# Attention kernel: a row layout for the clip bounds, and another order of maxima, scores and passes

**Trace summary.** How to read it: one execution, slowest core, us unless ns; L and a number is a source line. 1 busy time by engine, 2 the same in 40 slices (tenths; PEclk the granted TensorE clock), 3 DMA queues, 4 the chain that set the end, 5 groups by cost and what they waited for, 6 DMA issues and landing times.

```text
span 1370.5 us, 29247 instructions
## 1 busy us (share of the span) xinstructions
PE 1130.8 (83%) x11485; PEld 764.2 (56%) x11489; DVE 846.7 (62%) x1550; ACT 719.9 (53%) x1366; POOL 378.0 (28%) x437
## 2 busy tenths in 40 slices
PE   7896979696969696969696969696798979897997
PEld 6674656464647464646464646453455545554655
DVE  7565666675758585858485858485656441366453
ACT  2122666565747474747475747474656454442432
POOL 5534334243434333334242433003000000021320
PEclk9897899898989898989798989898979578899999
DMA  7637545554454454545454453414343200000000
GB/s 231 209 101 218 131 90 157 108 148 109 134 107 138 102 147 102 154 97 151 90 156 106 140 112 112 99 49 78 87 130 63 72 14 27 1 1 1 3 1 31
DMA packets 136335, 137.20 MB, mean 100 GB/s; under 512 B 36967, under 2 KB 108522, under 8 KB 136170
## 3 DMA queue, kind: packets, MB, share of 16 engines
q1 hardware_dynamic: 130698, 128.85, 36.9%
q10 hardware_dynamic: 5472, 6.23, 1.7%
HBM read 97.20 MB, written 37.81 MB: 99 GB/s over the span
## 4 chain that ended last, share of the span: by engine, by line
PE 67%; issue 12%; DVE 10%; ACT 5%; SPq 3%; DMA 3%; ACTq 0%; POOLq 0%; DVEq 0%
PE acc L1816 19%; PE st L1784 15%; PE kps L1732 8%; PE mx L1770 8%; DVE mxp L1208 4%; PE misc L1770 4%; DVE free_k L1465 2%; ACT prob L1017 2%; DMA kst<-kscr 1%; PE setB L2075 1%; PE mx L1622 1%; PE acc L1627 1%; ACT prob L1104 1%; PE mx L1766 1%; DMA kscr<-o_sb 1%
## 5 line engine op out<-in xcount | busy, mean ns | idle before, releaser
L1208 DVE TENSOR_REDUCE mxp<-mx 128x1 f32<-128x512 f32 x709 | 465.6, 682 | 143.6 <-PE mx L1770 100.9
L1017 ACT ACTIVATE prob<-st 128x512 f32<-128x512 f32 x704 | 390.7, 597 | 228.6 <-PE st L1784 220.0
L1784 PE MATMUL st<-qst,kst 51*128 51x256 f32 x2048 | 357.5, 321 | 28.1 <-ACT prob L1017 16.3
L1784 PEld LDWEIGHTS st<-qst,kst 51*128 51x128 f32 x2048 | 275.7, 197 | 156.2 <-ACT prob L1017 80.1
L1816 PE MATMUL acc<-prob,v_raw 128*17 128x256 f32 x2816 | 205.2, 413 | 96.5 <-issue 95.8
L1770 PE MATMUL mx<-kst,qst 51*128 51x512 f32 x633 | 245.8, 442 | 15.6 <-DVE mxp L1208 13.5
L1208 DVE TENSOR_REDUCE mxp<-misc 128x1 f32<-128x512 f32 x315 | 214.9, 682 | 49.9 <-PE misc L1770 42.9
L1017 ACT ACTIVATE xn<-st 128x512 f32<-128x512 f32 x320 | 182.7, 597 | 104.6 <-PE st L1784 102.3
L1816 PEld LDWEIGHTS acc<-prob,v_raw 128*17 128x17 f32 x2816 | 68.3, 101 | 162.6 <-issue 110.2
L1770 PE MATMUL misc<-kst,qst 51*128 51x512 f32 x315 | 138.3, 439 | 10.7 <-DVE mxp L1208 6.6
L1770 PEld LDWEIGHTS mx<-kst,qst 51*128 51x128 f32 x633 | 113.6, 196 | 43.3 <-DVE mxp L1208 38.0
(11 more groups left out here) (426 smaller groups left out, 1296.8 us busy)
## 6 DMA issues: line engine op xcount, KB each, us to landing
kst<-kscr SPq DMA_DIRECT2D x240, 128.0 KB, 2.5
kscr<-kraw SPq DMA_DIRECT2D x100, 256.0 KB, 2.7
kst<-kscr SPq DMA_DIRECT2D x240, 64.0 KB, 2.6
ctx<-in_ctxT SPq DMA_DIRECT2D x93, 128.0 KB, 2.6
ctx<-in_ctxT SPq DMA_DIRECT2D x184, 64.0 KB, 2.5
low<-lscr SPq DMA_DIRECT2D x16, 512.0 KB
kscr<-prob SPq DMA_DIRECT2D x16, 256.0 KB, 3.8
kscr<-o_sb SPq DMA_DIRECT2D x12, 256.0 KB, 3.9
```

The source lines that it names most:

```text
L1017: act.activation(exps(unit_at(n)), st_bank("scores", unit_at(n))[:, :], ACT.Exp).then_inc(exp_done, 1)
L1208: dve.reduce_max(at, bank_of_max(n)[:, :], AX.X).then_inc(max_red, 1)
L1784: mm = pe.matmul(st_bank("scores", n)[:, h * T:(h + 1) * T], kst[row, j // 2, at:at + P], qst[row, 2 * (q % 3) + j // 2, :], start=True, s ...
```

**Timings so far.**

| what | before |
|---|---|
| median of three runs | 1363.15 us (1361.12 to 1364.47) |
| the profiled execution: time, span | 1372.27 us, 1370.5 us |
| busy share: PE, PEld, VectorE, ScalarE, GpSimd | 83%, 56%, 62%, 53%, 28% |
| chain that ended last | PE 67%, issue 12%, VectorE 10%, ScalarE 5% |
| granted clock of TensorE, 400 to 411 us / 411 to 422 us / 422 to 455 us | 0.58 / 0.96 / 1.00 |
| PE busy in the same three stretches | 2.47 of 11 us / 11.00 of 11 us / 32.33 of 33 us |
| granted clock, 1070 to 1080 us, 1080 to 1090 us, 1090 to 1100 us | 0.50, 0.50, 0.77 |
| one reduction of a maxima bank (VectorE) x1024 | 0.682 us |
| one copy of half a value chunk (VectorE) | 0.42 us |
| one exponential of a score bank (ScalarE) x1024 | 0.597 us |

**Task.**

```python
q = (query @ Wq + bq).reshape(B, Nq, H, D).transpose(0, 2, 1, 3)
k = (key_value @ Wk + bk).reshape(B, Nkv, H, D).transpose(0, 2, 1, 3)
v = (key_value @ Wv + bv).reshape(B, Nkv, H, D).transpose(0, 2, 1, 3)
attn = jnp.einsum('bhqd,bhkd->bhqk', q, k) * scale
attn = jnp.clip(attn, -CLAMP, CLAMP)                         # CLAMP = 10000
attn = jax.nn.softmax(attn, axis=-1)
x = jnp.einsum('bhqk,bhkd->bqhd', attn, v).reshape(B, Nq, Cq) @ Wo + bo
```

**Patch.** The eight bound columns `lowc` go into a 32-column tile; VectorE turns it in 32 x 32 blocks into `lowr` (at unit 62 of the step before), and `write_low` sends rows of 32 numbers in four transfers, where it sent 1024 single numbers in one. The zeroing of `qst` moves behind the branch on the flag, in the common branch behind the addition to `clip_done`. In a group, the fourth maxima matmul moves into the next group, behind the values, and scores and passes are interleaved singly. The sums of a step are finished at unit 6 instead of 7, ScalarE's half copies of keys and values come one unit later, and some semaphores are merged.

```diff
-                    sp.dma_start(lscr[q].rearrange("(j n p) -> p j n", j=4, n=QT), lowc[:, :, :]).then_inc(low_set, 16)
+                for n in range(4):
+                    sp.dma_start(lscr[q].rearrange("(r n c) -> n r c", n=4, c=32)[n],
+                                 lowr[32 * n:32 * n + 8, :]).then_inc(low_set, 16)
...
+            def zero_rows(q, clipped):
+
+                if q == 0 or q + 2 >= NQ:
+                    return
+                pool.wait_ge(st_ps, UQ * q)
+                pool.wait_ge(k_2, min(KLEAD + 4 * q, NCH))
+                pool.wait_ge(clip_done, UQ * q + clipped)
+                to = 2 * ((q + 2) % 3)
+                for r in (32, 96):
+                    pool.memset(qst[r:r + 3, to:to + 2, :].bitcast(F32), 0.0).then_inc(zero_set, 1)
+                pool.wait_ge(zero_set, 2 + 2 * q)
+
             for q in range(NQ):
                 pool.wait_ge(flag_set, q + 1)
                 clipping = pool.value_load(flag[0:1, 0:1])
-                if q > 0 and q + 2 < NQ:
-                    pool.wait_ge(st_ps, UQ * q)
-                    pool.wait_ge(k_2, min(KLEAD + 4 * q, NCH))
-                    pool.wait_ge(clip_done, UQ * q)
-                    to = 2 * ((q + 2) % 3)
-                    for r in (32, 96):
-                        pool.memset(qst[r:r + 3, to:to + 2, :].bitcast(F32), 0.0).then_inc(zero_set, 1)
-                    pool.wait_ge(zero_set, 2 + 2 * q)
                 with pool.If(clipping != 0):
...
                 with pool.Else():
                     pool.sem_inc(clip_step, 3 * UQ)
                     pool.sem_inc(clip_done, UQ)
+                    zero_rows(q, 0)
...
+            def turn_low(q):
+
+                dve.wait_ge(low_col, q + 1)
+                wait(dve, low_set, 80 * (q - 1) + 64)
+                dve.transpose(lowr[:, :], lowc[:, :]).then_inc(low_row, 1)
...
-                if t == 7 and q > 0:
+                if t == 6 and q > 0:
                     take_sums(q - 1)
                     normalise(q - 1)
                 if q + 1 < NQ:
                     shift_step(q + 1, t)
+                    if t == 62:
+                        turn_low(q + 1)
...
                     score_half(n, 1)
-                    next(some, None)
+                    if n and n - 1 + AHEAD < NU:
+                        max_unit(n - 1 + AHEAD)
                     if more:
                         max_unit(n + AHEAD)
                     next(some, None)
+                    score_half(n + 2, 0)
+                    next(some, None)
+                    score_half(n + 2, 1)
                     next(some, None)
                     if more:
                         max_unit(n + 1 + AHEAD)
                     next(some, None)
+                    next(some, None)
+                    score_half(n + 1, 0)
+                    next(some, None)
+                    score_half(n + 1, 1)
+                    next(some, None)
                     if more:
                         max_unit(n + 2 + AHEAD)
-                    for h in range(2):
-                        score_half(n + 2, h)
-                    for _ in range(2):
-                        next(some, None)
-                    if more:
-                        max_unit(n + 3 + AHEAD)
-                    for _ in range(3):
-                        next(some, None)
-                    for h in range(2):
-                        score_half(n + 1, h)
+                    next(some, None)
+                    next(some, None)
```

More of the change, by code:

```diff
@@ L132, in build @@
         identb = sb("identb", [P, P], BF16)
-        lowc = sb("lowc", [P, 4, QT])
+        lowc = sb("lowc", [P, 32])
+        lowr = sb("lowr", [P, 32])
         negclip = sb("negclip", [P, 1])
@@ L259, in build @@
             sem(n) for n in ("x_in", "x_rest_in", "w_in", "wv_in", "wq_in", "bo_in", "x_bias"))
-        consts, rest_set, bqs_set = sem("consts"), sem("rest_set"), sem("bqs_set")
+        consts, rest_set, weights_set = sem("consts"), sem("rest_set"), sem("weights_set")
         ln_st, ln_ag, ln_sq, ln_rc, ln_xn = (sem(f"ln_{n}") for n in ("stats", "aggr", "sqrt", "recip", "out"))
@@ L264, in build @@
         qscr_w, qst_in = sem("qscr_written"), sem("qst_in")
-        rows_set, w_lo_set, vcol_set, zero_set = sem("rows_set"), sem("w_lo_set"), sem("vcol_set"), sem("zero_set")
+        rows_set, low_row, vcol_set, zero_set = sem("rows_set"), sem("low_row"), sem("vcol_set"), sem("zero_set")
         ctx_in = [sem(f"ctx_in{n}") for n in range(4)]
@@ L352, in build @@
                 mx_users.append(("max", n + AHEAD))
-            if t == 7 and 0 < q < NQ - 1:
+            if t == 6 and 0 < q < NQ - 1:
                 mx_users.append(("finish", q - 1))
@@ L538, in write_low @@
             def write_low(q):
-                sp.wait_ge(low_col, q + 1)
-                with nc.allow_non_contiguous_dma("1024 bounds from columns to a row"):
-                    sp.dma_start(lscr[q].rearrange("(j n p) -> p j n", j=4, n=QT), lowc[:, :, :]).then_inc(low_set, 16)
+                sp.wait_ge(low_row, q + 1)
+                for n in range(4):
+                    sp.dma_start(lscr[q].rearrange("(r n c) -> n r c", n=4, c=32)[n],
+                                 lowr[32 * n:32 * n + 8, :]).then_inc(low_set, 16)
             def read_low(q):
-                sp.wait_ge(low_set, 32 * q + 16)
+                sp.wait_ge(low_set, 80 * q + 64)
                 wait(sp, clip_done, UQ * q)
@@ L566, in _ @@
             sp.wait_ge(q_ps, B)
-            load_padded(1, qz2[:, 0:4, :], 11)
+            load_padded(1, qz2[:, 0:4, :], 12)
             for half in (slice(0, C2), slice(C2, P)):
@@ L634, in _ @@
                         sp.wait_ge(q_ps, B)
-                        sp.wait_ge(w_lo_set, 3)
+                        sp.wait_ge(weights_set, 4)
                     if 0 <= 8 * (q - 2) + k < len(small):
@@ L763, in clip @@
                 pool.tensor_scalar(p, p, 1.0, None, ALU.min).then_inc(clip_step, 1)
-                pool.wait_ge(low_set, 32 * (q + 1))
+                pool.wait_ge(low_set, 80 * (q + 1))
                 pool.wait_ge(clip_step, 3 * n + 1)
@@ L786, in _ @@
                         clip(q * UQ + t)
+                        if t == 3:
+                            zero_rows(q, 4)
                         if t % 16 == 14 and k_job(q, t // 16 * 2) is not None:
@@ L880, in queries @@
             def queries(b):
-                act.wait_ge(bqs_set, 1)
+                act.wait_ge(weights_set, 1)
                 act.wait_ge(q_ps, b + 1)
@@ L934, in low_bound @@
                 act.wait_ge(m_clip, 2 * q + 1)
-                wait(act, low_set, 32 * q)
-                act.activation(lowc[:, :, :], shift[:, :, :], ACT.Exp, bias=negclip[:, :],
+                wait(act, low_row, q)
+                act.activation(lowc[:, 0:8], shift[:, :, :].rearrange("p j n -> p (j n)"), ACT.Exp, bias=negclip[:, :],
                                scale=-1.0).then_inc(low_col, 1)
@@ L955, in load_first @@
             def load_first(n):
-                act.wait_ge(rows_set, 8 if n < 4 else 10)
+                act.wait_ge(rows_set, 9 if n < 4 else 11)
                 act.wait_ge(*written(2 * n))
@@ L1019, in _ @@
                     save_acc(q - 1)
-                if t % 4 == 0:
+                if t % 4 == 1:
                     c = k_job(q, t // 8)
@@ L1164, in _ @@
             dve.memset(spad[:, :, :, :], 0.0).then_inc(rows_set, 1)
+            dve.memset(lowc[:, :], 0.0).then_inc(rows_set, 1)
             for r in (32, 96):
@@ L1303, in _ @@
             dve.wait_ge(wq_in, 32)
-            dve.tensor_scalar(bqs[:, :], bq[:, :], DH ** -0.5, None, ALU.mult).then_inc(bqs_set, 1)
+            dve.tensor_scalar(bqs[:, :], bq[:, :], DH ** -0.5, None, ALU.mult).then_inc(weights_set, 1)
             ones_rows(0, 4)
@@ L1327, in _ @@
                 shift_step(0, m - LD)
+            turn_low(0)
             dve.wait_ge(part_step, 3)
@@ L1332, in _ @@
             for raw, hi, lo in weights:
-                dve.tensor_tensor(lo, raw, hi.bitcast(F32), ALU.subtract).then_inc(w_lo_set, 1)
+                dve.tensor_tensor(lo, raw, hi.bitcast(F32), ALU.subtract).then_inc(weights_set, 1)
             def add_norm(k, banks):
@@ L1719, in passes @@
                     if i == 0:
-                        wait(pe, w_lo_set, 0 if split_at[q, k] else 3)
+                        wait(pe, weights_set, 0 if split_at[q, k] else 4)
                         pe.wait_ge(part_step, 3 + 2 * (split_at[q, k] + 1))
@@ L1756, in max_unit @@
                 q, m = n // UQ, n % UQ
+                if n == AHEAD:
+                    pe.wait_ge(qst_in, 256)
                 if m == 0:
@@ L1909, in _ @@
                 filling(f)
-            pe.wait_ge(rows_set, 10)
+            pe.wait_ge(rows_set, 11)
             for n in range(0, AHEAD, 2):
```

**After the run.** Change in run time: -13.5%.

| what | before | after |
|---|---|---|
| median | 1362.13 us (4 runs, 1352.80 to 1364.47) | 1177.59 us (4 runs, 1171.77 to 1178.45) |
| ratio | | 0.8647, 95% interval 0.8598 to 0.8697 |
| ratio once more, on another chip | 1353.93 us | 1179.92 us: 0.8721, interval 0.8690 to 0.8752 |
| span of the profiled execution | 1370.5 us | 1176.1 us |
| busy share: PE, VectorE, ScalarE, GpSimd | 83%, 62%, 53%, 28% | 91%, 71%, 60%, 32% |

The change takes 13.5% off the time. On a second chip seven of the thirteen runs of the kernel before, and four of the ten runs with the order alone, were slower ones, and the medians used for that chip are those of the others.

The account below looks back on a forecast made before the run. TensorE was taken as the bound within a step, with one stop a step; 1363 - 138 - 14 - 26 - 11 - 20 + 14 = 1168 us, said as 1160 for small first and last stops, range 1125 to 1195 us.

Parts of the forecast that it names:

- The bound and the stop: TensorE bounds a step at 3.17 us a group; its 13 stops at first values, 137.6 us, shrink to 1 us each.
- The main cause: At GpSimd's branch, silent 12.30 us: its code stands behind the transfer of 1024 single numbers on the same transfer engines.
- The branch taken earlier: On GpSimd: the branch is taken at the flag, some 4 us earlier, before the first values need it.
- Step 14: TensorE's 14.09 us wait for key blocks, queued behind the same kind of transfer, goes: 14 us.
- The clock behind the stops: TensorE's clock returns late after each stop: 2 us each, 26 us in all, plus 11 us behind step 14's stop.
- The new order of a group: In each group, moved fourth maximum and mixed passes and scores save 0.08 us, some 20 us over 240 groups.
- The sum: Whole kernel: 1363 - 138 - 14 - 26 - 11 - 20 + 14 = 1168 us, put at 1160 for small first and last stops.
- The strongest way to the other side: Branch's 12 us are its own and only move; shift chain stops TensorE 1 us more a step: 1378 us; slower 0.02.

**Why the prediction was right, and where its terms were off.**

**The bound and the stop.** The prediction said that TensorE is the bound inside a step and loses its time in one stop a step, at the first products of exponentials and values, which wait for GpSimd to pass its branch. That holds. From 200 to 1000 us TensorE was idle for 137.6 us ahead of those products before, in 13 stops; in the same stretch after, the waits there, for exponentials now, sum to 4.4 us. The prediction left 1 us of each stop; 0.8 us is left at the step measured (3.84 us between two products where a group takes 3.06).

**The main cause.** The transfer of 1024 single numbers to HBM, once a step, held up what was moved behind it, above all the code of GpSimd's branch; without it the branch is short. With the bounds alone turned and sent as rows, and everything else as before, the kernel took 1203.5 us (one run) against about 1333 us before, both on a second chip: 129 of the 150 us that the change without its new order gained there. GpSimd was silent for 12.30 us at its branch in the kernel before, for 12.29 us with the branch alone moved ahead, and for 3.38 us with the transfer alone changed. The traces show the late code: the last 8 KB packet of an instruction queue started 10.2 to 11.4 us into the silence in the kernel before, and 1.0 to 1.5 us into it with the transfer alone changed, and GpSimd went on 1.1 to 1.9 us behind the end of that packet in both. The packets name no engine; that they are GpSimd's is read from this distance. Why the DMA engines moved only 13 GB/s for 10.5 us behind the single numbers stays open. The Trainium skill, "Runtime: NRT & Kernel Launch", section on instruction fetch mechanics, says that a taken branch to a page outside the current window forces a DMA fetch before execution goes on; this trace agrees, with a code packet in each silence of 3.3 to 3.8 us in steps 1 to 11 of the kernel after. The Trainium skill, "DMA: Bandwidth & Descriptors", rules for kernel authors, says that a last dimension that is not contiguous lowers to one descriptor per element; this trace agrees, with 15,616 packets under 512 bytes fewer.

**The branch taken earlier.** The prediction had it start 4 us earlier and be done before the values need it. At the step measured it started 1.5 us earlier, from the last values of the step before it, as GpSimd first did work that stood ahead of the branch. Moving the zeroing alone gained 19 us, and about 21 us on top of the bounds (1203.5 to 1182.3 us); both rest on a single run. Alone, it left a stop of 8.2 us.

**Step 14.** The prediction put 14.09 us of waiting for key blocks down to the same transfer. That holds: with the bounds alone changed, TensorE no longer waited for key blocks, and in the changed kernel no wait for a DMA appears on it between 830 and 900 us. The last three steps and the tail gave 43 us, against 25 us counted for step 14 (14 for the wait, 11 for the clock). The rest holds the stops of steps 13 and 15 (5.42 and 3.47 us on the chain before), of which the first is also among the 13 stops, and the low clock behind them.

**The clock behind the stops.** The prediction took 2 us a stop, 26 us in all, and 11 us for step 14 as returned. Without the new order this term held: the granted clock between 200 and 900 us rose from 0.90 to 1.00, and a step went from 65.8 to 53.2 us, 12.6 us less, where the stop itself had taken 137.6 / 13 = 10.6; the 2.0 us between them are an estimate of what the clock gave back, as the two traces are of different chips. With the new order the clock rose only to 0.97, and to 0.95 on another chip. In step 14 TensorE ran at 0.51 again, from 876 to 892 us, where the kernel without the order, on another chip, kept 1.00.

**The new order of a group.** The prediction gave it 20 us, from groups 0.08 us shorter. The groups did shorten, by 0.10 us, from 3.17 to 3.07. This is the step that failed: a shorter group was not a shorter step. With and without the order the kernel took 1179.9 and 1180.1 us on one chip, and a step 53.8 and 53.5 us. The 16 groups of a step gain 1.6 us, and two things take it back. TensorE's wait for the flag that VectorE computes near the end of each step grew (20.4 against 9.5 us in 13 steps, 0.8 us each). And behind that wait the clock fell to 0.50 in 11 of 13 steps, against none without the order; at 0.50 values take 1.84 us, not 0.99, and scores 0.72 us, not 0.43. How much each took is not separated. On the kernel before, the order alone did gain 18 us (ratio 0.9866, 0.9792 to 0.9940), though its trace too has a stretch at 0.50 behind the flag that the kernel before lacks. Why it gained there and not here is not shown.

**The sum.** 1160 us forecast, 1177.6 measured. The miss of 18 us is close to the 20 us of the order: with that term at nothing the sum gives 1180 us. That the sizes match this well is partly luck: the two traces differ by 194.4 us, and the medians by 184.5.

**The strongest way to the other side**, a branch that takes its 12 us by itself, was ruled out by the kernel with the bounds alone changed: its branch took 3.0 to 3.6 us.

**What to carry to other kernels.**

Look for transfers of single elements even where nobody waits for their data: a 4 KB transfer whose values were never used in this execution cost about 129 of 1333 us, because code and key blocks came late behind it. An idle time that the profile puts down to nothing ("issue"), on the engine that waits for another engine's branch, is read off that other engine's silence, and the next thing to look at is what the DMA queues carry then, instruction queues included. A gain per group counts only if the stages between the groups and the granted clock hold; compare whole steps.

**What the runs showed of the hardware that was not expected.**

- In the first ten branches of each trace GpSimd was silent for 3.0 to 3.8 us with the bounds sent as rows (alone, and in the whole change). It was silent for 9.6 to 13.7 us where 1024 single numbers had been issued 0.6 to 3.9 us earlier (kernel before, and the zeroing alone moved). The silence ended 1.1 to 1.9 us behind the last 8 KB code packet in all but three, in which the packet itself took 3.2 to 3.4 us.
- 1024 numbers of 4 bytes took 9.4 us from issue to the next transfer with nothing else on SyncE's queue, the same 4 KB in 32 rows 2.2 us, the issue of its four transfers included. The packets of the 1024 numbers are recorded within 0.7 us; behind them the DMA engines moved 13 GB/s for 10.5 us.
- Of two kernels with the same matmuls in another order, one was granted 0.95 and one 1.00 over 700 us, with TensorE busy for 658.6 and 665.3 us of them. In the first TensorE was never idle for more than 1.6 us in one piece, and its clock fell behind such idle times of 1.5 and 1.6 us. In the second it fell once, behind 2.3 us, and no other idle time was over 1.1 us.
